# Gated attention block: each engine branches at its own place, with a new load order, an fp32 first projection and a new stage order

### Which function is being tuned?

```python
# layer 0
memory_proj = memory @ W_mem.T                         # 'bme,de->bmd'
attn = softmax(hidden @ memory_proj.T / sqrt(256))
memory_context = attn @ memory_proj
gate = sigmoid(concat([hidden, memory_context]) @ W_gate.T + b_gate)
x = rmsnorm(hidden + gate * memory_context) * norm_w
# layer 1
q = (layernorm(x) * ln_q_g + ln_q_b) @ Wq * 64 ** -0.5
k, v = split(media @ Wkv, 2)
sim = where(media_mask, q @ k.T, finfo.min)            # by head
x = x + tanh(attn_gate) * ((softmax(sim) @ v) @ Wo)
h = layernorm(x) * ln_ff_g + ln_ff_b
x = x + tanh(ff_gate) * (gelu(h @ W1, exact) @ W2)
```

### What does the change do?

- The flag is one matmul of the tiles' marks with a vector of signs (+1, and -1 for the last tile of each batch), and one comparison with -4.
- ScalarE, GpSimd, VectorE and TensorE branch each at its own mark in the prologue; TensorE after the first scores.
- W_mem is loaded by ScalarE's queue. Wkv comes in two halves, the values' first; the last context tile of batches 1 to 3 comes and is transposed before their other tiles.
- The first x goes in fp32 through two banks, and its projection `y` is two fp32 matmuls in place of six on split parts; the split parts of x are made later (`xpair`). The split of W_mem moves behind the branch.
- The second of the first two probability tiles is scaled by VectorE instead of GpSimd; the product of the gate's context half with W_mem is a stage of its own (`gatemem`); five dummy matmuls follow the first value projection; the rest of the list has a new order.

```diff
+DUMMIES = (3, 2)
 ...
 PROLOGUE = (
-    ("wmem",), ("xT", 0), ("ctxT", 0), ("y", 0), ("any",), ("exp", "ctx", 0, 0), ("ctxT", 2), ("scores", "ctx", 0, 0),
-    ("tiles",), ("flag",),
+    ("any",), ("xT", 0), ("ctxT", 0), ("flag",), ("y", 0), ("branch", "ACT"), ("exp", "ctx", 0, 0), ("tiles",),
+    ("ctxT", "hot"), ("branch", "POOL"), ("scores", "ctx", 0, 0), ("branch", "DVE"), ("norm", "ctx", 0, 0),
+    ("look", "PE"), ("branch", "PE"),
 )
 ...
 HOT_KEYS = (
-    ("norm", "ctx", 0, 0), ("weights",), ("spread", "ctx", 0, 0), ("v", "hot", 0, 0), ("xT", 1), ("ctxT", 1),
-    ("v", "hot", 0, 1), ("u", 0), ("ctxT", 3), ("splitq", 0), ("splitq", 1), ("y", 1), ("gate", 0), ("fuse", 0),
-    ("rms", 0), ("scores", "ctx", 1, 0), ("mask",), ("k", "hot", 0), ("xhat", 0), ("v", "hot", 1, 0), ("k", "hot", 1),
 ...
+    ("v", "hot", 0, 0), ("dummy", 0), ("dummy", 1), ("ctxT", 1), ("v", "hot", 0, 1), ("weights",),
+    ("spread", "ctx", 0, 0), ("wmem",), ("xpair",), ("xT", 1), ("splitq", 0), ("v", "hot", 1, 0), ("splitq", 1),
+    ("k", "hot", 0), ("u", 0), ("y", 1), ("gatemem",), ("v", "hot", 1, 1), ("scores", "ctx", 1, 0), ("ctxT", 2),
+    ("ctxT", 3), ("gate", 0), ("k", "hot", 1), ("exp", "ctx", 1, 0), ("fuse", 0), ("lnq",), ("norm", "ctx", 1, 0),
 ...
+        busy = ident[:, :].bitcast(BF16)
 ...
             load_x(0)
-            load(wmem_sb[:, :, :], w_mem.rearrange("(p k) e -> p k e", k=K), w_in["wmem"])
             load(mask_tiles[:, :], mask.rearrange("b (t n) -> (b t) n", n=P), w_in["tiles"])
-            load(ctx_sb[:, KT:B * KT, :], ctx_in[1:B].rearrange("b (t p) e -> p (b t) e", p=P), ctx_arrived[1])
-            load(wkv_sb[:, :], wkv, w_in["wkv"])
+            load(wkv_sb[:, INNER:2 * INNER], wkv[:, INNER:2 * INNER], w_in["wvalue"])
+            load(ctx_tiles[:, 1:B, HOT, :], ctx_in[1:B, HOT * P:M, :].rearrange("b p e -> p b e"), ctx_arrived[1])
+            load(wkv_sb[:, 0:INNER], wkv[:, 0:INNER], w_in["wkey"])
+            for b in range(1, B):
+                load(ctx_tiles[:, b, 0:HOT, :], ctx_in[b, 0:HOT * P, :].rearrange("(t p) e -> p t e", p=P),
+                     ctx_arrived[2])
             load(wgate_sb, w_gate.rearrange("(k p) f -> p k f", p=P), w_in["wgate"])
+            load_x(1)
 ...
             load(stage[:, :].rearrange("p (k n) -> p k n", k=K), wq.rearrange("(p k) n -> p k n", k=K), w_in["wq"])
-            load_x(1)
 ...
+            sc.dma_start(wmem_sb[:, :, :], w_mem.rearrange("(p k) e -> p k e", k=K)).then_inc(w_in["wmem"], 16)
             sc.dma_start(ctx_sb[:, 0:KT, :], ctx_in[0].rearrange("(t p) e -> p t e", p=P)).then_inc(ctx_arrived[0], 16)
 ...
+                    if st == ("xT", 0):
+                        sc.wait_ge(pe["xT"], 1)
+                        nc.scalar.copy(q_in[:, 0, :], path.bank(st, 0)[:, 0:N]).then_inc(act["x32"], 1)
+                    elif kind == "xpair":
 ...
-                        any_v = path.bank(("tiles",))[0:1, 0:B * KT].rearrange("a (b t) -> a b t", t=KT)
-                        chain(nc.vector.reduce_max(flag_work[:, 0:B], any_v[:, :, 0:HOT], AX_X))
 ...
+                        nc.vector.tensor_scalar(short_flag[:, :], path.bank(("tiles",))[0:1, 0:1], -float(B), None,
+                                                ALU.is_equal).then_inc(flag_ready, 1)
 ...
+                            if n == 1:
+
+                                ve_.wait_ge(dve["rcp"], 2)
+                                nc.vector.tensor_scalar(probs[:, 1, :], expd[:, 1, :], row_rcp[:, 1, 0:1], None,
+                                                        ALU.mult).then_inc(dve["probs"], 1)
 ...
+                    elif kind == "dummy":
+
+                        for _ in range(DUMMIES[st[1]]):
+                            nc.tensor.matmul(SPREAD[1][:, 0:N], busy[:, 0:P], busy[:, :], start=True, stop=True)
 ...
                         if c == 1:
+                            te.wait_ge(w_in["wmem"], 16)
+                            te.wait_ge(act["x32"], 1)
+                            te.wait_ge(dve["x32"], 1)
+                            free(path, st)
+                            for k in range(K):
+                                last = nc.tensor.matmul(path.bank(st)[:, 0:N], wmem_sb[:, k, :], q_in[:, k, :],
+                                                        start=k == 0, stop=k == K - 1)
+                            last.then_inc(pe["y"], 1)
+                            continue
 ...
-            run(paths[1], PRO)
+            look, cut = 1 + PRO.index(("look", "PE")), 1 + PRO.index(("branch", "PE"))
+            run(paths[1], PRO[:look])
             te.wait_ge(flag_ready, 1)
             short = te.value_load(short_flag[0:1, 0:1], min_val=0, max_val=1)
+            run(paths[1], PRO[look:cut])
             with te.If(short == 1):
-                run(paths[1], paths[1].plan[len(PRO):])
+                run(paths[1], paths[1].plan[cut:])
```

More of the change, by code:

```diff
@@ new lines @@
+    ("q", 0, 0), ("mask",), ("q", 0, 1), ("scores", "head", 0, 0), ("splito", 0), ("xT", 2), ("splito", 1),
+    ("exp", "head", 0, 0), ("q", 0, 2), ("scores", "head", 0, 1), ("norm", "head", 0, 0), ("gate", 1),
+    ("scores", "head", 0, 2), ("exp", "head", 0, 1), ("q", 0, 3), ("spread", "head", 0, 0), ("norm", "head", 0, 1),
+    ("fuse", 1), ("exp", "head", 0, 2), ("v", "hot", 3, 0), ("rms", 1), ("y", 2), ("scores", "head", 0, 3),
+    ("xhat", 1), ("av", 0, 0), ("spread", "head", 0, 1), ("norm", "head", 0, 2), ("v", "hot", 3, 1),
@@ new lines @@
+    ("scores", "ctx", 2, 0), ("exp", "head", 0, 3), ("wo", 0, 0), ("xhT", 1), ("norm", "head", 0, 3), ("xT", 3),
+    ("exp", "ctx", 2, 0), ("norm", "ctx", 2, 0), ("av", 0, 1), ("spread", "head", 0, 2), ("q", 1, 0), ("q", 1, 1),
+    ("spread", "head", 0, 3), ("scores", "head", 1, 0), ("q", 1, 2), ("spread", "ctx", 2, 0), ("exp", "head", 1, 0),
+    ("scores", "head", 1, 1), ("u", 2), ("av", 0, 2), ("exp", "head", 1, 1), ("norm", "head", 1, 0),
+    ("scores", "head", 1, 2), ("gate", 2), ("fuse", 2), ("wo", 0, 1), ("wo", 0, 2), ("rms", 2), ("av", 0, 3),
@@ new lines @@
+    ("xhat", 2), ("norm", "head", 1, 1), ("q", 1, 3), ("spread", "head", 1, 0), ("wo", 0, 3), ("exp", "head", 1, 2),
+    ("xhT", 2), ("scores", "head", 1, 3), ("av", 1, 0), ("y", 3), ("ln2", 0), ("exp", "head", 1, 3),
+    ("norm", "head", 1, 2), ("spread", "head", 1, 1), ("exp", "ctx", 3, 0), ("q", 2, 0), ("scores", "ctx", 3, 0),
+    ("wo", 1, 0), ("q", 2, 2), ("norm", "head", 1, 3), ("norm", "ctx", 3, 0), ("spread", "head", 1, 2),
+    ("scores", "head", 2, 0), ("av", 1, 1), ("spread", "head", 1, 3), ("q", 2, 1), ("spread", "ctx", 3, 0),
@@ new lines @@
+    ("scores", "head", 2, 1), ("norm", "head", 2, 0), ("exp", "head", 2, 0), ("u", 3), ("scores", "head", 2, 2),
+    ("exp", "head", 2, 1), ("gate", 3), ("rms", 3), ("fuse", 3), ("av", 1, 2), ("spread", "head", 2, 0),
+    ("wo", 1, 1), ("xhat", 3), ("q", 2, 3), ("norm", "head", 2, 1), ("av", 1, 3), ("wo", 1, 2), ("xhT", 3),
+    ("scores", "head", 2, 3), ("exp", "head", 2, 2), ("av", 2, 0), ("norm", "head", 2, 2), ("spread", "head", 2, 1),
+    ("exp", "head", 2, 3), ("q", 3, 0), ("wo", 1, 3), ("q", 3, 1), ("scores", "head", 3, 0), ("norm", "head", 2, 3),
@@ new lines @@
+    ("q", 3, 2), ("spread", "head", 2, 2), ("x2hat", 0), ("scores", "head", 3, 1), ("exp", "head", 3, 0),
+    ("av", 2, 1), ("norm", "head", 3, 0), ("wo", 2, 0), ("ln2", 1), ("exp", "head", 3, 1), ("scores", "head", 3, 2),
+    ("av", 2, 2), ("spread", "head", 2, 3), ("exp", "head", 3, 2), ("norm", "head", 3, 1), ("x2hat", 1),
+    ("wo", 2, 1), ("q", 3, 3), ("h2T", 0, 0), ("spread", "head", 3, 0), ("av", 2, 3), ("spread", "head", 3, 1),
+    ("wo", 2, 2), ("norm", "head", 3, 2), ("split1", 0), ("split1", 1), ("h2T", 0, 1), ("av", 3, 0),
@@ L87 @@
+    ("scores", "head", 3, 3), ("spread", "head", 3, 2), ("wo", 2, 3), ("norm", "head", 3, 3), ("exp", "head", 3, 3),
[6 rows of a table added]
 )
 GENERAL_START = (
[L91 to L94, removed]
+    ("ctxT", 1), ("weights",), ("spread", "ctx", 0, 0), ("wmem",), ("xpair",), ("xT", 1), ("splitq", 0),
@@ L95 @@
+    ("splitq", 1), ("u", 0), ("y", 1), ("gatemem",), ("scores", "ctx", 1, 0), ("ctxT", 2), ("ctxT", 3), ("gate", 0),
+    ("exp", "ctx", 1, 0), ("fuse", 0), ("lnq",), ("norm", "ctx", 1, 0), ("rms", 0), ("xhat", 0), ("xhT", 0),
+    ("q", 0, 0), ("mask",), ("splito", 0), ("splito", 1),
 )
@@ L225, in gated_attention_block @@
         tile_any = sb("tile_any", [B * KT, 1])
-        flag_work = sb("flag_work", [1, 4 * B])
+        tile_sign = sb("tile_sign", [B * KT, 1])
         short_flag = sb("short_flag", [1, 1], I32)
@@ L307, in gated_attention_block @@
         x_in = [sem(f"x_in{b}") for b in range(B)]
-        ctx_arrived = [sem("ctx_first_in"), sem("ctx_rest_in")]
-        w_in = {n: sem(f"{n}_in") for n in ("mask", "tiles", "wmem", "wgate", "bgate", "normw", "ln", "lnq", "gates", "wkv",
-                                            "wq", "wo", "w1", "w2")}
```

(129 more changed lines are left out.)

21 lines of the change are left out of this document (7 added, 14 removed), and 13 rows, old and new, of the table HOT_KEYS.

### Where does the old version spend its time?

The page is one execution under the profiler, slowest core; times in us unless marked ns, Lnnn a source line. Parts: engine busy times, 40 slices in busy tenths (PEclk is TensorE's granted clock), DMA queues, the critical chain, the costliest instruction groups (busy, mean ns, idle before and its releaser), DMA issues.

```text
span 218.6 us, 4447 instructions
## 1 busy us (share of the span) xinstructions
PE 208.6 (95%) x1488; PEld 170.5 (78%) x1488; DVE 148.6 (68%) x525; ACT 129.4 (59%) x410; POOL 72.3 (33%) x71
## 2 busy tenths in 40 slices
PE   7849999999989999999999999999999999999994
PEld 3437854889676887897968888888788789988993
DVE  0554797785998577888688968999759673325410
ACT  3243567368677576677479638879399760248400
POOL 2030003705463703370604460775838115000000
PEclk9975999999999999999999999999999999999999
DMA  5993050000050000000000000001500000100011
GB/s 169 388 325 127 3 168 24 1 4 0 0 181 14 1 3 1 0 4 1 0 3 0 4 0 1 3 0 31 164 3 0 3 0 26 52 24 0 4 50 55
DMA packets 8465, 10.06 MB, mean 46 GB/s; under 512 B 1010, under 2 KB 7668, under 8 KB 8052
## 3 DMA queue, kind: packets, MB, share of 16 engines
q1 hardware_dynamic: 7908, 9.45, 12.7%
q10 hardware_dynamic: 528, 0.26, 0.4%
HBM read 8.66 MB, written 1.05 MB: 44 GB/s over the span
## 4 chain that ended last, share of the span: by engine, by line
PE 87%; DVE 5%; DMA 4%; SPq 2%; issue 1%; ACT 0%
PE bank L423 49%; PE bank L1147 8%; PE bank L1119 7%; PE bank L1242 7%; DMA probs<-in_L_xattn_W_gate_dram 4%; PE bank L1157 3%; PE bank L1197 3%; PE bank L1205 3%; PE bank L1102 2%; SPq L459 2%; PE bank L1187 1%; PE bank L1073 1%; DVE squares L891 1%; DVE expd L849 1%; DVE x_sb L1012 1%
## 5 line engine op out<-in xcount | busy, mean ns | idle before, releaser
L523 POOL TENSOR_TENSOR probs<-expd,row_rcp 128x512 f32<-128x512 f32 x40 | 43.9, 1122 | 61.2 <-DVE row_rcp L859 61.1
L637 ACT ACTIVATE expd<-expd,neg_max 128x128 f32<-128x128 f32 x128 | 49.7, 394 | 1.1 <-DVE neg_max L849 1.1
L849 DVE CUSTOM_DVE_ANT_0 expd<-bank,mask_bias 128x128 f32<-128x128 f32 x128 | 28.3, 286 | 2.6 <-PE bank L1119 2.5
L423 PE MATMUL bank<-xhT_pair,wq_pair 128*128 128x256 f32 x192 | 26.8, 293 | 0.0
L423 PE MATMUL bank<-wo_pair,oT_pair 128*128 128x256 f32 x192 | 25.6, 286 | 0.9 <-DVE oT_pair L944 0.9
L423 PEld LDWEIGHTS bank<-xhT_pair,wq_pair 128*128 128x128 f32 x192 | 24.0, 191 | 3.0 <-issue 1.6
L423 PEld LDWEIGHTS bank<-wo_pair,oT_pair 128*128 128x128 f32 x192 | 23.9, 190 | 2.4 <-issue 1.2
L637 ACT ACTIVATION_READ_ACCUMULATOR expd<-expd,neg_max 128x1 f32 x128 | 24.6, 192 | 0.0
L423 PE MATMUL bank<-wq_pair,gelu_pair 128*128 128x256 f32 x192 | 23.8, 284 | 0.2
L423 PEld LDWEIGHTS bank<-wq_pair,gelu_pair 128*128 128x128 f32 x192 | 23.4, 191 | 0.8 <-DVE x_sb L1012 0.6
L1147 PE MATMUL bank<-ident,probs 128*128 128x128 f32 x160 | 22.3, 283 | 0.0
(11 more groups left out here) (137 smaller groups left out, 348.9 us busy)
## 6 DMA issues: line engine op xcount, KB each, us to landing
stage<-in_L_xattn_W_dram SPq DMA_DIRECT2D x2, 1024.0 KB, 5.2
x_sb<-in_x_dram SPq DMA_DIRECT2D x4, 256.0 KB, 6.8
wkv_sb<-in_L_xattn_Wkv_dram SPq DMA_DIRECT2D x1, 1024.0 KB, 8.4
stage<-in_L_xattn_Wq_dram SPq DMA_DIRECT2D x1, 1024.0 KB, 9.5
stage<-in_L_xattn_Wo_dram SPq DMA_DIRECT2D x1, 1024.0 KB, 5.4
out_dram<-x_sb SPq DMA_DIRECT2D x8, 128.0 KB, 1.8
ctx_sb<-in_ctx_dram SPq DMA_DIRECT2D x1, 768.0 KB, 6.3
probs<-in_L_xattn_W_gate_dram SPq DMA_DIRECT2D x1, 512.0 KB, 8.0
```

Source lines behind the costliest of these rows:

```text
L423: last = nc.tensor.matmul(bank_ap, lhs(a), rhs(c), start=start and n == 0, stop=stop and n == 2)
L523: nc.gpsimd.tensor_tensor(probs[:, r, :].rearrange("p (h k) -> p h k", h=hb), expd[:, r, :].rearrange("p (h k) -> p h k", h=hb), row_rcp[: ...
L637: last = nc.scalar.activation(here, here, ACT.Exp, bias=neg_max[:, r, h:h + 1], scale=-1.0, accum_out=row_sum[:, r, h:h + 1])
L849: last = nc.vector.tensor_tensor_reduce(expd[:, r, h * w:(h + 1) * w], SC[n % 2][:, h * w:(h + 1) * w], mask_bias[:, first:first + w], -1. ...
```

### How long did it take before?

| what | value |
|---|---|
| median of 3 runs | 219.87 us (219.45 to 220.33) |
| the profiled execution: its own time, and its span | 220.37 us, 218.6 us |
| mean granted TensorE clock, share of full speed | 0.984 |
| busy: PE, PEld, DVE | 208.6, 170.5, 148.6 us |
| busy: ACT, POOL | 129.4, 72.3 us |
| chain that ended last: PE, DVE, DMA, SPq, issue | 87%, 5%, 4%, 2%, 1% |

### Faster or slower?

New time over old: 0.9745, so faster.

The changed kernel takes 214.47 us (214.26 to 214.69), against 220.1 us for the kernel before in the same comparison: a ratio of 0.9745, 95% interval 0.9712 to 0.9777, so 5.6 us are gained. The profiled execution of the changed kernel took 214.26 us with a span of 212.4 us, 6.2 us less than before.

The account below looks back on a forecast made before the run. TensorE was taken to set the end in the first 25 us. Pause filled 1.9 us plus clock held 2.4 us, less dummies 0.5 us, gave 3.8 us gained: predicted 216.0 us, range 213.8 to 219.3.

Parts of the forecast that it names:

- the path runs through TensorE: First 25 us: the chain of waits runs through TensorE almost from 12.37 us to the last output; its path stays full afterwards.
- the pause for the flag and the branch would fill: After the score matmuls: most of TensorE's 2.36 us standstill fills with work needed anyway, 1.9 us gained.
- the clock would hold: Early stretches at reduced clock: if TensorE keeps busy, the clock should not fall; 2.4 us taken of 2.7 us.
- the five dummies would cost 0.5 us: Five dummy matmuls on TensorE: at most 1.1 us, less if they fall into waits; 0.5 us taken.
- the scores would hardly move: Scores stand behind transposes waiting for context tiles, queued behind the values' weights and landing near 8.5 us as before.
- The sum of 3.8 us: Total gain, nearly all on TensorE's path: 1.9 + 2.4 - 0.5 = 3.8 us.
- the values' weights must be there early to fill the pause: After TensorE's branch behind its scores: value projections, whose weights are already there, fill most of the 2.36 us.
- the gate's weights could come too late: Gate's weights, behind three more issues, land later; clock falls, waits open in heads' stages: about 221.5 us; slower chance 0.08.

### Why was the prediction right, and where its sizes were off?

The main cause of the 5.6 us: in the first 24 us TensorE stood still for 5.36 us in the kernel before, 2.36 us of it in one pause for the flag and the branch, and for 1.43 us in the changed one; and since it no longer pauses there, its clock no longer falls to half for the matmuls behind the pause, which cost 3.0 us of its busy time. 3.9 us of idle time and 3.0 us of busy time, less 0.7 us for the dummies, make up the whole difference of the two spans (218.6 and 212.4 us); after 24 us TensorE idles about as long in both, 4.6 and 4.8 us.

- That the path runs through TensorE, and that time gained at its start reaches the end: right. TensorE is 97% busy after the change. It holds only because the later list was reordered too: with the later stages in their old order, behind the new start, a pause of 2.20 us opened at 52 us, 3.3 us at half clock followed, and the kernel took 216.98 us.
- That the pause for the flag and the branch would fill (1.9 us were put down): right, and the whole 2.36 us went. With the flag late again, and all else as changed, TensorE paused for 1.82 us and the kernel took 216.0 us, 1.5 us of the gain lost.
- That the clock would hold (2.4 us were put down, and 3.0 us of busy time measured): right; it reads 1.0 in all four executions. With 16 dummy matmuls in the pause of the kernel before, and no other change, the clock held in seven of ten executions and the time fell from 220.34 to 218.35 us. The clock is worth some 2.0 us in that kernel and not 3.0, since a wait of TensorE for VectorE grew from 0.71 to 1.30 us once it ran faster, and the matmuls behind the pause also began 0.4 us later; in the changed kernel that wait is gone, because the product behind it was moved later.
- That the five dummies would cost 0.5 us: too much. Without them the kernel took 214.25 us, the same; TensorE then waits 0.76 us for context tiles in their place.
- That the scores would hardly move, as the context tiles would land near 8.5 us as before: wrong. The last tiles of batches 1 to 3, now a load of their own, were there by 7.24 us, and the scores started at 7.67 instead of 9.05 us.
- The sum of 3.8 us: too small, mainly because the pause was the only wait in it. Three short waits of the kernel before were left out: 0.64 us before the first projection, 0.45 us for the context tiles, and 0.71 us for the transposed gate weights, 1.8 us together. By the spans, 6.2 us were gained, 2.4 us more than the sum: about 1.6 us from these waits (some 0.2 us of such waits is left), 0.5 us because the pause went wholly, and 0.5 us because busy time fell by 2.4 us where the sum had 2.4 - 0.5 = 1.9 us, less 0.2 us lost after 24 us. That the forecast came within 1.5 us of the measured 214.47 us is due to the two large terms, and both were put too low.
- That the values' weights must be there early to fill the pause: not borne out. With all of Wkv loaded behind the context the kernel took 214.5 us; Wkv landed at 10.3 us, TensorE waited 1.04 us for it, and about half of that was made up by the transposes of the gate's weights.
- That the gate's weights could come too late, the strongest way to slower: they did not, but it was close. Their transposes started as the weights landed, at 12.52 us; by then TensorE had two value projections to do, and the last of them had only just ended.

What stays open: the fp32 projection, the W_mem load on ScalarE's queue, the scaling on VectorE and the later product of the gate with W_mem were not undone one by one, so how the 1.8 us of short waits divide among them is argued from the timelines, not shown. With the late flag and the old loads together the time (216.39 us) can't be told from the late flag alone, though the trace shows a wait of 0.85 us for context tiles where the late flag alone had 0.16 us.

### What carries over to other kernels?

Where one engine is busy 95% of the span, list every wait of it in the stretch that the change touches, short ones too: here three of them came to 1.8 us beside the one pause of 2.36 us. A pause costs twice when the clock falls behind it, here 3.0 us of busy time more. When a branch on data can't be avoided, make its flag before the last long piece of work that does not need it, so that the engine has that work to do while the flag is read. And look at work that is used as a filler as a stock: what is spent at the start may be missing later, where another engine sets the pace.

### What did the runs show of the hardware?

- In the two traces in which TensorE ran at half clock it had just stood still: for 2.36 us in the kernel before, with 0.54 granted over the next 7.2 us, and for 2.20 us with the later list in the old order, with 0.50 over 3.3 us. In the traces with a pause of 1.82 us (the flag made late again), and with waits of 0.85 and 1.81 us (the flag late and the old loads), the clock reads 1.00 over the first 24 us. Executions of one kernel differ: with the pause of the kernel before filled by dummies, three of ten show a mean clock of 0.992 and take 219.4 to 219.9 us, the others 217.8 to 218.7 us. The Trainium skill's page "TensorE: Matmul & The Clock Gate" (What's actually happening) says that the clock stands at one of two levels, 1.2 or 2.4 GHz; the stretch at 0.50 agrees with the lower one.
- A read flag and a branch are dear. In the kernel before the flag was made by 12.27 us, the gate's weights landed at 12.37 us, and the first matmul behind the branch started at 13.42 us, 1.15 us after the flag:

```profile
12.13 0.14 DVE L826 TENSOR_REDUCE short_flag<-flag_work 1x1 int32<-1x4 f32 x1
```

With the flag made late in the changed kernel it was 1.14 us, where the next matmul did not need the gate's weights. The Trainium skill's page "Runtime: NRT & Kernel Launch" (Instruction fetch mechanics) says that a taken branch out of the instructions at hand has to fetch its target; no trace here parts that from the reading of the flag. In the changed kernel no idle time stands between the scores and the value projection behind the branch, so there the branch costs TensorE nothing.
- The granted clock reads 1.00 in the first 6 us of every profiled run, yet the eight warm-up matmuls of 512 columns took 3.60 us in the kernel before, 0.45 us each, while 16 dummies of 256 columns took 1.92 us later, 0.12 us each. By columns the first ran at about half the later rate; the record of the clock does not show it.
